# Token shift, layer norm and gated feed-forward of a layer in one stage, shift and centring by two constant matrices

### What is the reference?

```python
def shift_tokens(t):
    a, s = jnp.split(t, 2, -1)
    s = jnp.pad(s, ((0, 0), (1, 0), (0, 0)))[:, :-1]
    return jnp.concatenate([a, s], -1)
...
def ffn_layer(x, g, bln, W1, b1, W2, b2):
    mu = x.mean(-1, keepdims=True)
    var = ((x - mu) ** 2).mean(-1, keepdims=True)
    xn = (x - mu) / jnp.sqrt(var + 1e-05) * g + bln
    hg = xn @ W1 + b1
    a, gate = jnp.split(hg, 2, -1)
    return a * jax.nn.gelu(gate, approximate=False) @ W2 + b2
for i in range(DEPTH):
    x = attn_layer(shift_tokens(x), Wqkv[i], q_scale[i], k_scale[i], Wo[i]) + x
    x = ffn_layer(shift_tokens(x), ln_g[i], ln_b[i], W1[i], b1[i], W2[i], b2[i]) + x
```

### What does the change do?

One stage `feed_forward` takes the place of `shift_tokens`, `layer_norm` and `geglu` in each of the six layers. Two constant matrices `L.centre[:, 0]` and `L.centre[:, 1]`, made once, hold the rows 0 to 63 and 64 to 127 of identity minus 1/128; the first multiplies the chunk, the second the chunk displaced by one token, into the same PSUM bank, which then holds the shifted and centred activations. ScalarE squares that bank, and VectorE copies it to `xc`. The variance, the root and its spreading are computed as before. Work of the layer norm of chunks 2 and 3 stands between the up-projections of chunks 0 and 1, the down-projection of a chunk stands behind the second up-projection tile of the next chunk, and the loops over chunks are written out. `L.XS` is gone, and the weight loads of the next layer are issued at the start of the stage.

```diff
 def first_weights(nc, C, L):
 
-    def body(loaded):
+    def body(loaded, cleared, made):
...
+
+            @block.vector
+            def _(dve):
+                nc.vector.memset(L.centre[:, :, :], 0.0).then_inc(cleared, 1)
+                dve.wait_ge(cleared, 1)
+                for k in range(2):
+                    rows = slice(64 * k, 64 * k + 64)
+                    nc.vector.tensor_tensor(L.centre[rows, k, :], C.ident[rows, :], C.mean_w[rows, :], ALU.subtract).then_inc(made, 1)
+    run_stage(nc, ["loaded", "cleared", "made"], body)
...
-def shift_tokens(nc, C, L):
-
-    def body(shifted):
-        with nc.Block() as block:
-            @block.vector
-            def _(dve):
-                v = lambda t: t[64:P, :].rearrange("p (b s) -> p b s", b=B)
-                nc.vector.memset(v(L.XS)[:, :, 0:1], 0.0)
-                nc.vector.tensor_copy(L.XS[0:64, :], C.XT[0:64, :])
-                nc.vector.tensor_copy(v(L.XS)[:, :, 1:S], v(C.XT)[:, :, 0:S - 1]).then_inc(shifted, 1)
-    run_stage(nc, ["shifted"], body)
-
-
-def geglu(nc, C, L, layer_after):
-
-    def body(loaded, a_ready, g_ready, gelu_ready, h_ready, y_ready, added):
+def feed_forward(nc, C, L, layer_after):
+
...
+            xc, sq, diag = (sb(n, [P, NCH, CH]) for n in ("xc", "sq", "diag"))
...
+            cols = lambda c: slice(c * CH, (c + 1) * CH)
+            half = lambda h: slice(h * NT2, (h + 1) * NT2)
+            variance = lambda h: C.ps[6 + h][:, 0:NT2]
+            spread = lambda c: C.ps[(6, 5, 7, 6)[c]]
...
             @block.tensor
             def _(pe):
-                with pe.Fori(0, NCH // 2) as i:
-                    for j, (q, t) in enumerate(jobs):
-                        i0, n = FIT[t]
-                        if j >= 2:
-                            pe.wait_ge(h_ready, i * 6 + (j - 1))
-                        x = C.HT[:, bass.ds(i * (2 * CH) + q * CH, CH)]
-                        nc.tensor.matmul(C.ps[j % 2][0:n, :], L.W1[:, FI + i0:FI + i0 + n], x, start=True, stop=True).then_inc(g_ready, 1)
-                        nc.tensor.matmul(C.ps[2 + j % 2][0:n, :], L.W1[:, i0:i0 + n], x, start=True, stop=True).then_inc(a_ready, 1)
-                    for q in range(2):
-                        for t, (i0, n) in enumerate(FIT):
-                            pe.wait_ge(h_ready, i * 6 + (3 * q + t + 1))
-                            mm = nc.tensor.matmul(C.ps[4 + q][:, :], L.W2[0:n, t, :], hb[0:n, q, t, :], start=(t == 0), stop=(t == 2))
-                        mm.then_inc(y_ready, 1)
-                    pe.wait_ge(added, i * 2 + 2)
+
+                def centre(c):
+                    two = lambda x: x.rearrange("p (b s) -> p b s", b=CH // S)
+                    nc.tensor.matmul(C.ps[c][:, :], L.centre[:, 0, :], C.XT[:, cols(c)], start=True, stop=False, skip_group_check=True)
+                    nc.tensor.matmul(two(C.ps[c])[:, :, 1:S], L.centre[:, 1, :], two(C.XT[:, cols(c)])[:, :, 0:S - 1], start=False, stop=True, skip_group_check=True).then_inc(xc_full, 1)
+
+                def var(c):
+                    pe.wait_ge(squared, c + 1)
+                    for k in range(TPB):
+                        n = c % 2 * TPB + k
+                        mm = nc.tensor.matmul(variance(c // 2)[:, n:n + 1], sq[:, c, k * P:(k + 1) * P], C.mean_w[:, 0:1], start=True, stop=True, skip_group_check=True)
+                    mm.then_inc(var_ready, 1)
+
+                def spread_root(c):
+                    pe.wait_ge(spread_d, c + 1)
+                    pe.wait_ge(spread_a, c + 1)
+                    if c == 3:
+                        pe.wait_ge(scaled, 1)
+                    nc.tensor.matmul(spread(c)[:, :], C.ones[:, :], diag[:, c, :], start=True, stop=True).then_inc(root_spread, 1)
+
+                def up(q, t):
+                    i0, n = FIT[t]
+                    j = 3 * q + t
+                    if j == 0:
+                        pe.wait_ge(centred, NCH)
+                    if t == 0:
+                        pe.wait_ge(moved, q + 1)
+                    if j >= 2:
+                        pe.wait_ge(h_ready, j - 1)
+                    nc.tensor.matmul(C.ps[j % 2][0:n, :], L.W1[:, FI + i0:FI + i0 + n], C.HT[:, cols(q)], start=True, stop=True).then_inc(g_ready, 1)
+                    nc.tensor.matmul(C.ps[2 + j % 2][0:n, :], L.W1[:, i0:i0 + n], C.HT[:, cols(q)], start=True, stop=True).then_inc(a_ready, 1)
+
+                def down(q):
+                    if q >= 2:
+                        pe.wait_ge(added, q - 1)
+                    for t, (i0, n) in enumerate(FIT):
+                        pe.wait_ge(h_ready, 3 * q + t + 1)
+                        mm = nc.tensor.matmul(C.ps[4 + q % 2][:, :], L.W2[0:n, t, :], hb[0:n, q % 2, t, :], start=(t == 0), stop=(t == 2))
+                    mm.then_inc(o_full, 1)
+
+                centre(0)
+                centre(1)
+                var(0)
+                var(1)
+                centre(2)
+                centre(3)
+                spread_root(0)
+                spread_root(1)
+                var(2)
+                var(3)
+                up(0, 0)
+                up(0, 1)
+                spread_root(2)
+                up(0, 2)
+                up(1, 0)
+                spread_root(3)
+                up(1, 1)
+                down(0)
+                up(1, 2)
+                up(2, 0)
+                up(2, 1)
+                down(1)
+                up(2, 2)
+                up(3, 0)
+                up(3, 1)
+                down(2)
...
+            @block.vector
+            def _(dve):
+
+                def keep(c):
+                    dve.wait_ge(squared, c + 1)
+                    nc.vector.tensor_copy(xc[:, c, :], C.ps[c][:, :]).then_inc(centred, 1)
+
+                def add_eps(h):
+                    dve.wait_ge(var_ready, 2 * h + 2)
+                    nc.vector.tensor_scalar(ve[:, half(h)], variance(h), LN_EPS, None, ALU.add).then_inc(offset, 1)
+
+                def root(h):
+                    dve.wait_ge(y_ready, h + 1)
...
+                def scale(c):
+                    dve.wait_ge(centred, c + 1)
+                    dve.wait_ge(root_spread, c + 1)
+                    nc.vector.tensor_tensor(xc[:, c, :], xc[:, c, :], spread(c)[:, :], ALU.mult).then_inc(scaled, 1)
+
+                def gate(q, t):
+                    n = FIT[t][1]
+                    j = 3 * q + t
+                    dve.wait_ge(gelu_ready, j + 1)
+                    dve.wait_ge(a_ready, j + 1)
+                    if t == 0 and q >= 2:
+                        dve.wait_ge(o_full, q - 1)
+                    nc.vector.scalar_tensor_tensor(hb[0:n, q % 2, t, :], C.ps[2 + j % 2][0:n, :], L.b1[0:n, 0, t:t + 1], ge[0:n, j % 2, :], ALU.add, ALU.mult).then_inc(h_ready, 1)
+
+                def residual(q):
+                    dve.wait_ge(o_full, q + 1)
+                    x = C.XT[:, cols(q)]
+                    nc.vector.scalar_tensor_tensor(x, C.ps[4 + q % 2][:, :], L.cols[:, 0:1], x, ALU.add, ALU.add).then_inc(added, 1)
+
+                keep(0)
+                add_eps(0)
+                keep(1)
+                root(0)
+                keep(2)
+                keep(3)
+                scale(0)
+                add_eps(1)
+                scale(1)
+                root(1)
+                gate(0, 0)
+                scale(2)
+                gate(0, 1)
+                gate(0, 2)
+                scale(3)
+                gate(1, 0)
+                gate(1, 1)
+                residual(0)
+                gate(1, 2)
+                gate(2, 0)
+                gate(2, 1)
+                residual(1)
+                gate(2, 2)
+                gate(3, 0)
+                gate(3, 1)
+                residual(2)
+                gate(3, 2)
+                residual(3)
 
...
+
+                def square(c):
+                    act.wait_ge(xc_full, c + 1)
+                    nc.scalar.activation(sq[:, c, :], C.ps[c][:, :], ACT.Square).then_inc(squared, 1)
...
+                def move(c):
+                    act.wait_ge(scaled, c + 1)
+                    nc.scalar.activation(C.HT[:, cols(c)], xc[:, c, :], ACT.Identity, scale=L.cols[:, 1:2], bias=L.cols[:, 2:3]).then_inc(moved, 1)
+
+                def gelu(q, t):
+                    n = FIT[t][1]
+                    j = 3 * q + t
+                    act.wait_ge(g_ready, j + 1)
+                    nc.scalar.activation(ge[0:n, j % 2, :], C.ps[j % 2][0:n, :], ACT.Gelu, bias=L.b1[0:n, 1, t:t + 1]).then_inc(gelu_ready, 1)
+
+                square(0)
+                square(1)
+                root(0)
+                square(2)
+                spread_diag(0)
+                spread_diag(1)
+                square(3)
+                root(1)
+                move(0)
+                move(1)
+                spread_diag(2)
+                spread_diag(3)
+                gelu(0, 0)
+                gelu(0, 1)
+                move(2)
+                gelu(0, 2)
+                gelu(1, 0)
```

(85 more changed lines are left out.)

### Where does the old version spend its time?

One profiled execution on the slowest core, in us unless ns is written; L12 is line 12 of the kernel. 1 busy time (PEld: TensorE's weight loads), 2 busy tenths in 40 slices (PEclk: granted clock), 3 DMA queues, 4 the chain that ended last, 5 costly groups with the idle time before them and its releaser, 6 DMA issues. The chain is left out here.

```text
span 4305.3 us, 70557 instructions
## 1 busy us (share of the span) xinstructions
PE 3508.9 (82%) x23314; PEld 2213.5 (51%) x23314; DVE 2785.1 (65%) x8756; ACT 2200.4 (51%) x5112; POOL 1365.9 (32%) x1044
## 2 busy tenths in 40 slices
PE   4834962586998899889989997999799967966888
PEld 3711331233776477557746774677477623433455
DVE  4665658565886688578848884877588645545533
ACT  1022421244886588568847873887488622323321
POOL 1210000003663466156606651664256300000000
PEclk6856975687998999999999998999899977976889
DMA  0004200321000000000010000000000004103100
GB/s 21 1 5 84 28 6 2 67 25 32 5 4 16 17 4 5 23 9 5 4 28 5 4 5 28 4 5 4 27 5 4 4 35 46 17 7 78 19 26 10
DMA packets 132936, 77.76 MB, mean 18 GB/s; under 512 B 56010, under 2 KB 124632, under 8 KB 132572
## 3 DMA queue, kind: packets, MB, share of 16 engines
q1 hardware_dynamic: 132572, 73.21, 8.7%
HBM read 52.35 MB, written 13.64 MB: 15 GB/s over the span
## 5 line engine op out<-in xcount | busy, mean ns | idle before, releaser
L1767 PE MATMUL psum<-Wqkv,xs 128*128 128x512 f32 x1152 | 629.7, 635 | 86.0 <-DVE xs L1882 54.0
L1990 POOL TENSOR_TENSOR t<-qk,TB 128x512 f32<-128x512 f32 x384 | 571.2, 1509 | 57.3 <-ACT sqk L2017 57.3
L1940 DVE CUSTOM_DVE_ANT_0 sml<-psum,win,nrq 128x160 f32<-128x160 f32 (+1 forms) x1536 | 471.6, 362 | 177.2 <-PE psum L1791 174.2
L2069 ACT ACTIVATE el<-sml,nml 128x160 f32<-128x160 f32 (+1 forms) x1536 | 510.0, 408 | 49.9 <-DVE nml L1940 48.3
L1995 POOL TENSOR_TENSOR t<-t,t 128x1024 f32<-128x1024 f32 x192 | 458.2, 2387 | 15.1
L1195 ACT ACTIVATE PT<-psum 128x1024 f32<-128x1024 f32 (+1 forms) x256 | 245.6, 969 | 404.3 <-PE psum L1038 221.1
L1998 POOL TENSOR_TENSOR t<-t,rt 128x512 f32<-128x512 f32 x192 | 204.0, 1063 | 654.7 <-DVE rt L1905 654.2
L1813 PEld LDWEIGHTS psum<-VV,pO 128*128 128x128 f32 x3072 | 379.2, 192 | 59.3 <-issue 37.3
L1813 PE MATMUL psum<-VV,pO 128*128 128x65 f32 x3072 | 389.1, 270 | 8.5 <-ACT pO L2084 6.1
L1001 PE MATMUL psum<-KS,QS 48*128 48x256 bf16 (+2 forms) x1024 | 195.9, 308 | 188.1 <-DMA KS<-qk_parts 94.2
L1791 PE MATMUL psum<-kTl,qTl 64*128 64x160 f32 (+1 forms) x3072 | 293.7, 310 | 0.0
(11 more groups left out here) (488 smaller groups left out, 6622.8 us busy)
## 6 DMA issues: line engine op xcount, KB each, us to landing
qk_parts<-parts SPq DMA_DIRECT2D x24, 512.0 KB, 2.6
QS<-qk_parts SPq DMA_DIRECT2D x384, 32.0 KB
KS<-qk_parts SPq DMA_DIRECT2D x384, 32.0 KB
Wqkv<-in_L_ffn_Wqkv_dram SPq DMA_DIRECT2D x18, 512.0 KB, 4.9
VP<-VV SPq DMA_DIRECT2D x192, 32.5 KB, 1.9
Wo<-in_L_ffn_Wo_dram SPq DMA_DIRECT2D x6, 512.0 KB, 6.1
mi<-in_mask_Bx1xSxS_ik_dram SPq DMA_DIRECT2D x1, 2048.0 KB, 8.7
WV<-in_L_ffn_expert_wv_dram SPq DMA_DIRECT2D x4, 512.0 KB
```

Source lines behind the costliest of these rows:

```text
L1767: nc.tensor.matmul(F[:, :], xs[:, u // 2 % 2, u % 2 * P:(u % 2 + 1) * P], Wqkv[:, w:w + CH], start=True, stop=True).then_inc(p_full, 1)
L1940: last = nc.vector.tensor_tensor_reduce(sm[:, c % 2, k, 0:W], SC[c % 2][:, hh, x * W:(x + 1) * W], win[:, u % 2, 0, KW - W:KW], nrq8[:, u ...
L1990: nc.gpsimd.tensor_tensor(t2[:, :, H, d * H2:(d + 1) * H2], qk[:, :, H, (1 - d) * H2:(2 - d) * H2], TB[:, u % 2, :, d * H2:(d + 1) * H2].u ...
L2069: last = nc.scalar.activation(e[:, c % 2, k, KW - W:KW], sm[:, c % 2, k, 0:W], ACT.Exp, scale=-1.0, bias=nm[:, c % 2, k:k + 1])
```

### How long did it take before?

| | |
|---|---|
| time, median of 3 (lowest to highest) | 4304.17 us (4302.78 to 4307.29) |
| the profiled execution: its own time | 4307.23 us |
| the profiled execution: its span | 4305.3 us |
| PE matmul busy | 3508.9 us (82%) |
| DVE busy | 2785.1 us (65%) |
| ACT busy | 2200.4 us (51%) |
| GpSimd busy | 1365.9 us (32%) |
| DMA, mean rate over the span | 18 GB/s |

### What was expected?

TensorE's matmuls were taken to pace the feed-forward and a serial chain across engines the normalisation. Savings of about 7.7 us a layer, 46 us of 4304, gave 4258 us, range 4240 to 4277.

### Did it help?

| | before | after |
|---|---|---|
| time, median | 4303.48 us (4 runs, 4297.34 to 4307.29) | 4255.16 us (4 runs, 4251.06 to 4262.10) |
| span of the profiled execution | 4305.3 us | 4260.3 us |
| mean granted TensorE clock | 0.878 | 0.882 |

A forecast was written before the change was run, and what follows sets the result against it.

The forecast's parts named there:

- Start of the norm: Attention's end to first matmul, 4.1 us: one barrier and the shift copies go, about 1 us is left, 3.1 us less.
- First variances: First matmul to first variances: 16 centring passes instead of 8, squares read PSUM directly; about 8 us against 7.6.
- From variances to the first gated product: Barrier goes and first up-projections overlap the norm's second half; 15.1 us becomes an estimated 13 us.
- the Gelu table load: Between first variances and first gate: 1.28 us, hidden before, now stands in ScalarE's order behind the diagonals.
- From there to the end: First gate to last residual, 32.9 us: 66 passes, 28.4 us, plus 1.5 tail; 3 us less, 0.5 left for slow passes.
- The sum: All parts of the stretch in six layers: about 7.7 us a layer, 46 us of 4304, giving 4258 us.
- the way to be slower: Clock stays at 0.50 for all 66 passes: each layer pays 29 us, gains 8, about 4430 us; slower, chance 0.04.
- the gain halved: Milder form of the low clock after the norm's gaps: half the gain, said to lie in the range 4240 to 4277 us.
- The earlier weight loads: Next layer's weight loads issued earlier: claimed to change nothing.

### Why was the prediction right?

The time was forecast at 4258 us and was 4255.16, a gain of 46 us forecast and 48 measured. The main cause: norm and projections of a layer became one stage, so that the first up-projection waits for the norm of its own chunk and for no barrier, and TensorE goes on with up-projections of chunks 0 and 1 while chunks 2 and 3 are still being normalised. With everything else of the change in place (matrices, written-out projections in their new order) but a stage boundary left between norm and projections, the ratio to the kernel before was 1.0001 (0.9982 to 1.0020); with the boundary gone but each engine finishing the norm first, it was 0.9935 (0.9912 to 0.9959); with the overlap, the change itself, 0.9891 (0.9872 to 0.9910). The last two intervals only just part. In the traces those three take 57.26, 53.22 and 50.59 us a layer, against 57.93 before: 4.04 us for the boundary and 2.63 for the overlap, 6.67 of the 7.34 gained. Of the 4.04 us, 0.66 lie ahead of the first variances, where their programs are the same and only the clock at the start differed. The whole change shows it in one place: the second half's variances came 14.48 us after attention, 0.63 later than the 13.85 before, but the first gated product followed them after 5.28 us instead of 12.00.

- Start of the norm: forecast, 3.1 us less a layer as one barrier and the shift copies go. Measured, 4.09 to 0.93 us, 3.16. Right as a length, but not as a gain of that edit (below).
- First variances: forecast, 8 us after the first matmul against 7.6, for twice the passes. Mis-sized: it was 6.62 against 7.31, mean of six layers. Only the first two chunks' eight passes stand ahead of these variances. They started at 1.2 GHz in four layers, where the variances came 7.1 to 7.3 us after the first matmul, and at 2.4 GHz in two, where they came after 5.44 us.
- From variances to the first gated product: forecast, 15.1 to 13 us. Measured, 14.45 to 12.21. Right in size, and the Gelu table load came onto the path as forecast: ScalarE loaded it from 1393.46 us, and the first Gelu followed at 1394.76. The load took 1.28 us; it began 0.02 us after the activation ahead of it, and the next one 0.02 us behind it. The Trainium skill (ScalarE: Activation LUTs, "What ACT_TABLE_LOAD costs") gives about 1283 ns for the load and some 1380 ns for a drain with it. The first figure agrees; no drain shows in these rows, and the measured 1.28 us is what the switch cost here. The chunks' later scaling with Identity, between Gelus, loaded no table: there were six loads ahead of Gelus, one a layer. By the Trainium skill (ScalarE: Activation LUTs, "Table sets: the hidden batching unit") cheap functions, Identity among them, are in every set; the trace agrees.
- From there to the end: forecast, 32.9 to 30.5 us. Mis-sized as a saving: 32.08 to 30.84, 1.24 us instead of 2.4. The end value was near; the start value was that of the first layer, which was the slowest of the six (59.71 us against a mean of 57.93), since in the first two layers the projections ran longer at 1.2 GHz than in the others. Two of the six changed layers also began their up-projections at 1.2 GHz, and took 32.97 and 31.43 us instead of 30.16.
- The sum: given as 7.7 us a layer, 46 us in all, but the forecast's own lengths add up to 3.1 - 0.4 + 2.1 + 2.4 = 7.2, 43 us, or about 4261. Measured, 3.16 + 0.69 + 2.24 + 1.24 = 7.33. That 7.2 is so near 7.33 is in part luck: two size errors of opposite sign, 1.1 us too little at the first variances and 1.2 too much at the end, met.

The parts say where the time left the timeline, not which edit took it away, and here the forecast said too much: it credited 3.1 us a layer to the copies and one barrier going. But with the matrices alone, norm and projections in separate stages, the kernel took 1.0018 of the time before: 4.67 us won up to the first variances (1.51 of them by a higher clock when attention ended) came back as 5.02 us behind them. The second variances come 6.93 us after the first instead of 2.45, as eight centring passes and two spreading matmuls stand between, so the norm's second half is ready no earlier than before, and there the projections wait for it. In the changed kernel the projections begin with chunks 0 and 1 and don't. With the shift copies and the mean matmuls put back into the single stage, in the norm's old order, a layer took 1.34 us more by the trace, some 8 of the 48 us, and by the times nothing that can be told (0.9916 against 0.9891, overlapping intervals).

The order of the projections on its own, in the kernel before, gave 0.9977, about 10 us: TensorE no longer idles for 1.42 us between the two passes of the old loop. With the matrices alone at 1.0018, the two nearly cancel, which agrees with the 1.0001 of both together.

The clock was named as the way to be slower, if it stayed at 1.2 GHz for all 66 remaining passes. It didn't: in four of the six layers it was at 1.00 from the first up-projection on, and in the other two it was back at 1.00 at the latest 2.3 us behind the first gate. The forecast also said that the gain halved would lie in its range; that would be 4281 us, over its end of 4277.

The clock is the strongest rival for the gain as well. With matmuls added to the old norm that no one reads, the projections started at 2.4 instead of 1.2 GHz in all six layers, and the time stayed the same (1.0001, 0.9988 to 1.0015). Those matmuls cost something themselves, but a gain of 48 us from the clock would have shown. So the clock doesn't carry the result alone. It is a part of the boundary's price: with the boundary kept, TensorE was busy for 3.53 of 8.70 us in the first layer and then ran at 0.67 of its clock for 5.2 us; in the change it had one gap of 1.54 us there and ran at 1.00 from the first up-projection on. In that layer the boundary itself held the first up-projection back by 2.40 us, 1.64 for the norm's last chunks and 0.76 for the barrier, and on average over the layers the low clock cost 0.9 us behind the first gate (30.79 us from there to the end, where the same projections took 29.86 at 1.00). How the rest of the 4.04 us divides was not separated.

The earlier weight loads were forecast to change nothing. No run moved them alone. With only the projections' order changed in the kernel before, and the loads still in that stage, the part from the first gate to the end took as long in the five layers that have them as in the sixth, which has none (29.85 to 29.87 us).

### What carries over to other kernels?

A stage boundary between two steps that work chunk by chunk can cost far more than its barrier, here 4.04 us a layer where the barrier was some 0.76: the second step's first chunk waits for the first step's last, and TensorE's clock was lower behind the wait. Before giving an edit the time that a stretch loses, follow what it adds behind the point where the stretch ends; a norm that started 3.16 us earlier with twice the passes handed all of it back. Take the lengths of a repeated stretch from all its repeats, not from the first.

### What did the runs show of the hardware?

The same instructions took 5.44 or 7.1 to 7.3 us from the first centring matmul to the first variances, by whether the granted clock was 1.00 or 0.50 when attention ended, and that differed from layer to layer within one execution. The fourth changed layer was at 1.00 there, and dropped later instead:

```profile
2590.90:2602.90 12.00, 11.04 (x42) 6.29 (x42) 4.91 (x14) 5.21 (x11) 0.00 (x0) 1.00 0.60 187
2602.90:2612.00 9.10, 7.57 (x20) 3.90 (x20) 3.03 (x10) 5.65 (x11) 0.00 (x0) 0.62 0.00 0
2612.00:2642.50 30.50, 29.79 (x70) 12.12 (x68) 12.37 (x17) 8.26 (x12) 0.00 (x0) 1.00 0.00 0
```

It is the longest of the six, 51.64 us against 49.98 for the shortest: what it won at the start it lost again, 32.97 us from the first gate to the end against 30.16. The kernel before spread over 4272.85 to 4309.85 us in 27 runs, 0.9%, three quarters of the change's gain, so single times a few us apart don't rank two such kernels.
